# Cross-attention values: five rounded 128-row passes in place of plain float32 products of 96 rows

## The edit

The context and the value weights are each split into a rounded high part and a rest. The first 128 of the 192 channels take three passes (high by high, low by high, high by low). The last 64 channels of the context are laid twice over the 128 rows, against a weight tile with the high part in its upper 64 rows and the rest in its lower 64, so that two passes cover all four combinations. The split of the weights is made once, that of the context per batch in a new step `B.cs` at the head of the order. The keys still take the 96-row copy of the context.

```diff
-ORDER = ("A.n0 S.wo ...
+ORDER = ("B.cs A.n0 S.wo ...
...
+        c_f = sb("c_f", [P, KC, NK])
+        c_hi = sb("c_hi", [P, KC, NK], F32R)
+        c_lo = sb("c_lo", [P, KC, NK], F32R)
...
+        xv_raw = stage[0]
...
                 sp.dma_start(c_T[:], cT[b]).then_inc(ld_c, 16)
+                sp.dma_start(c_f[:], cF[b]).then_inc(ld_c, 16)
...
             sp.wait_ge(w_split, 4)
+            sp.dma_start(xv_raw, xwv.rearrange("p k n -> p (k n)")).then_inc(ld_xv, 16)
             sp.dma_start(PLAIN[0][1][:], PLAIN[0][0]).then_inc(ld_plain, 16)
...
                 elif fill in ("cv0", "cv1"):
                     n = int(fill[2])
-                    mm = product_f32(S[0:NK, 0, :], lambda k: c_T[:, k, :],
-                                     lambda k: w_xv[:, k, n * 512:(n + 1) * 512], range(KC))
+                    if n == 0:
+                        wait(pe, "pool_b", b, "c_lo")
+                        if not again:
+                            pe.wait_ge(xv_split, 3)
+
+                    cols = slice(n * 512, (n + 1) * 512)
+                    w_hi, w_lo, w_both = w_xv[0][:, 0, cols], w_xv[1][:, cols], w_xv[0][:, 1, cols]
+                    for i, (c, w) in enumerate(((c_hi[:, 0, :], w_hi), (c_lo[:, 0, :], w_hi), (c_hi[:, 0, :], w_lo),
+                                                (c_hi[:, 1, :], w_both), (c_lo[:, 1, :], w_both))):
+                        mm = nc.tensor.matmul(S[0:NK, 0, :], c, w, start=i == 0, stop=i == 4)
...
+                if fill == "cs":
+                    act.wait_ge(ld_c, 32 * b + 32)
+                    if again:
+                        wait(act, "pe_b", b - 1, "cv1")
+                    nc.scalar.copy(c_hi[:], c_f[:]).then_inc(s, 1)
...
             def output_weights():
+                act.wait_ge(ld_xv, 16)
+                nc.scalar.copy(w_xv[0][:].rearrange("p k n -> p (k n)"), xv_raw).then_inc(xv_split, 1)
...
             def output_weights():
+                dve.wait_ge(xv_split, 1)
+                nc.vector.tensor_tensor(w_xv[0][P // 2:P, 1, :], xv_raw[P // 2:P, H * DX:2 * H * DX],
+                                        w_xv[0][P // 2:P, 1, :].bitcast(F32), ALU.subtract).then_inc(xv_split, 1)
...
+                if fill == "cs":
+                    wait(pool, "act_b", b, "c_hi")
+                    nc.gpsimd.tensor_tensor(c_lo[:], c_f[:], c_hi[:].bitcast(F32), ALU.subtract).then_inc(sems["pool_b"], 1)
...
+            def values_lo():
+                pool.wait_ge(xv_split, 1)
+                nc.gpsimd.tensor_tensor(w_xv[1][:], xv_raw[:, 0:H * DX], w_xv[0][:, 0, :].bitcast(F32), ALU.subtract)\
+                    .then_inc(xv_split, 1)
...
+    def halves(w):
+
+        w = np.asarray(w)
+        return np.ascontiguousarray(np.stack([w[..., :P, :], np.concatenate([w[..., P:, :]] * 2, -2)], -2))
```

More of the change, by code:

```diff
@@ L44 @@
 R_ALL = R_MAX + 1
-ORDER = ("A.n0 S.wo A.n1 R.wo S.xn A.n2 R.xn B.cv0 C.x2t A.v X.x A.n3 C.ff B.x1t C.res A.n4 B.ck B.cq0 A.n5 "
+ORDER = ("B.cs A.n0 S.wo A.n1 R.wo S.xn A.n2 R.xn B.cv0 C.x2t A.v X.x A.n3 C.ff B.x1t C.res A.n4 B.ck B.cq0 A.n5 "
          "C.nrm B.cq1 A.mt B.n0 X.qk B.n1 A.s0 B.n2 A.s1 B.n3 A.s2 B.mt B.cv1 B.s0 A.o0 B.s1 A.s3 B.o0 A.s4 "
@@ L53 @@
 OFFSET = {"X": 2, "A": 1, "R": 0, "B": 0, "S": -1, "C": -1}
-NO_FILL = ("xn", "res", "nrm", "x", "h0", "h1", "h2", "h3")
+NO_FILL = ("cs", "xn", "res", "nrm", "x", "h0", "h1", "h2", "h3")
 BY_BANK = ("ck", "cq0", "cq1", "qk")
@@ L92 @@
     "pool_r": "veps rstd x1b".split(),
-    "act_b": steps_of("B", {"ck": "k_hi0 k_hi1", "x1t": "x_hi", "cq0": "q0_bank0 q0", "cq1": "q1_bank0 q1",
+    "act_b": steps_of("B", {"cs": "c_hi", "ck": "k_hi0 k_hi1", "x1t": "x_hi", "cq0": "q0_bank0 q0", "cq1": "q1_bank0 q1",
                             "cv0": "v0", "cv1": "v1", "mt": "mt",
@@ L99 @@
                             **{f"o{n}": f"turn{n} rec{n} den{n} out{n}" for n in range(4)}}),
-    "pool_b": [f"o_lo{n}" for n in range(4)],
+    "pool_b": steps_of("B", {"cs": "c_lo", **{f"h{n}": f"o_lo{n}" for n in range(4)}}),
     "dve_s": "add stat0 stat1 aggr0 aggr1 norm0 norm1".split(),
@@ L106, with build_layer @@
 }
-def build_layer(nc, xT, x, cT, wqT, wkT, wvT, woS, xwq, xwk, xwv, xwo, bo, fwT, fa1, fa2, fb,
+def build_layer(nc, xT, x, cT, cF, wqT, wkT, wvT, woS, xwq, xwk, xwv, xwo, bo, fwT, fa1, fa2, fb,
                 ident_in, mask_in, alibi_in, out):
@@ L135, in build_layer @@
         w_xk = sb("w_xk", [PC, KC, H * DX])
-        w_xv = sb("w_xv", [PC, KC, H * DX])
+        w_xv = [sb("w_xv_hi", [P, KC, H * DX], F32R), sb("w_xv_lo", [P, H * DX], F32R)]
         w_xo = pair("w_xo", [P, MX, D])
@@ L213, in build_layer @@
         ld_plain = sem("ld_plain")
+        ld_xv, xv_split = sem("ld_xv"), sem("xv_split")
         ld_w = [sem(f"ld_w{n}") for n in range(5)]
@@ L246, in wait_apart @@
                 eng.wait_ge(q, v)
-        PLAIN = [(woS, w_o), (xwk, w_xk), (xwv, w_xv)]
+        PLAIN = [(woS, w_o), (xwk, w_xk)]
         WEIGHTS = [(wqT, w_q, stage[0][:, 0:512]), (wkT, w_k, stage[0][:, 512:1024]), (wvT, w_v, stage[0][:, 1024:1536]),
@@ L535, in b_ @@
                 slot_free("B", fill, b)
-                if fill in ("ck", "cv0"):
-                    pe.wait_ge(ld_c, 16 * b + 16)
+                if fill == "ck":
+                    pe.wait_ge(ld_c, 32 * b + 32)
                     if not again:
@@ L734, in b_ @@
                 s = sems["act_b"]
-                if fill == "ck":
+                if fill == "cs":
[3 more added lines that the diff above has]
+                    nc.scalar.copy(c_hi[:], c_f[:]).then_inc(s, 1)
+                elif fill == "ck":
                     wait(act, "pe_b", b, "ck_bank0")
@@ L1063, in b_ @@
             def b_(fill, b, again):
-                if fill[0] == "h":
+                if fill == "cs":
+                    wait(pool, "act_b", b, "c_hi")
+                    nc.gpsimd.tensor_tensor(c_lo[:], c_f[:], c_hi[:].bitcast(F32), ALU.subtract).then_inc(sems["pool_b"], 1)
+                elif fill[0] == "h":
                     n = int(fill[1])
@@ L1087, in ones_rows @@
                 pool.wait_ge(set_dve, N_SET)
-            run_iterations(pool, {-1: ones_rows}, X=x_step, A=nothing, R=r_, B=b_, S=s_, C=c_)
+            def values_lo():
+                pool.wait_ge(xv_split, 1)
+                nc.gpsimd.tensor_tensor(w_xv[1][:], xv_raw[:, 0:H * DX], w_xv[0][:, 0, :].bitcast(F32), ALU.subtract)\
+                    .then_inc(xv_split, 1)
+            run_iterations(pool, {-1: ones_rows, 0: values_lo}, X=x_step, A=nothing, R=r_, B=b_, S=s_, C=c_)
 def kernel(x, ctx_768, L0_attn_Wq, L0_attn_Wk, L0_attn_Wv, L0_attn_Wo, L0_xattn_Wq, L0_xattn_Wk, L0_xattn_Wv,
@@ L1125 @@
         "cT": np.asarray(ctx_768).transpose(0, 2, 1).reshape(nb, KC, PC, NK).transpose(0, 2, 1, 3),
+        "cF": halves(np.asarray(ctx_768).transpose(0, 2, 1)),
         "wqT": rows(np.asarray(L0_attn_Wq).T), "wkT": rows(np.asarray(L0_attn_Wk).T), "wvT": rows(np.asarray(L0_attn_Wv).T),
         "woS": rows(wo.reshape(-1, D)),
-        "xwq": rows(L0_xattn_Wq), "xwk": rows(L0_xattn_Wk, PC), "xwv": rows(L0_xattn_Wv, PC),
+        "xwq": rows(L0_xattn_Wq), "xwk": rows(L0_xattn_Wk, PC), "xwv": halves(L0_xattn_Wv),
         "xwo": rows(xwo.reshape(-1, D)), "bo": np.asarray(L0_xattn_bo),
```

## What the kernel has to compute

```python
def _L0_xattn_ref(x, context, Wq, Wk, Wv, Wo, bo):
    q = (x @ Wq).reshape(B, Nq, h, dh)          # 16 heads of 64
    k = (context @ Wk).reshape(B, Nk, h, dh)
    v = (context @ Wv).reshape(B, Nk, h, dh)
    scores = jnp.einsum('bqhd,bkhd->bhqk', q, k) * scale
    attn = jax.nn.softmax(scores, axis=-1)
    out = jnp.einsum('bhqk,bkhd->bqhd', attn, v).reshape(B, Nq, h * dh)
    return out @ Wo + bo
...
x = _layernorm(x + _L0_attn_ref(x, ...))
x = _layernorm(x + _L0_xattn_ref(x, ctx_768, ...))
x = _layernorm(x + _L0_ffn_ref(x, ...))
```

## Baseline

| what | value |
|---|---|
| median of 3 runs | 965.21 us (964.54 to 967.6) |
| the profiled execution | 973.47 us, span 971.6 us |
| TensorE matmul busy | 869.9 us, 90% |
| VectorE busy | 632.2 us, 65% |
| ScalarE busy | 359.3 us, 37% |
| GpSimd busy | 173.8 us, 18% |
| mean granted TensorE clock | 0.948 |

### Its profile

The page is one execution under the profiler, slowest core; times in us unless marked ns, Lnnn a source line. Parts: engine busy times, 40 slices in busy tenths (PEclk is TensorE's granted clock), DMA queues, the critical chain, the costliest instruction groups (busy, mean ns, idle before and its releaser), DMA issues.

```text
span 971.6 us, 24029 instructions
## 1 busy us (share of the span) xinstructions
PE 869.9 (90%) x9168; PEld 682.6 (70%) x9168; DVE 632.2 (65%) x1182; ACT 359.3 (37%) x569; POOL 173.8 (18%) x198
## 2 busy tenths in 40 slices
PE   3478999999999999999999999999999999999874
PEld 3357677786868778786868778686868777775744
DVE  6326575676758676776758676775758676675542
ACT  2032424335252524344252524344252524334230
POOL 2001030212213030212213030212213030212111
PEclk9568898999999999999999999999999998998986
DMA  5640210304031220304030210303030210300000
GB/s 183 185 148 20 85 52 25 113 24 125 11 114 31 81 64 19 115 22 123 18 112 25 87 58 28 106 22 123 22 114 20 92 52 30 94 23 6 11 1 11
DMA packets 64304, 63.04 MB, mean 65 GB/s; under 512 B 9016, under 2 KB 60344, under 8 KB 63952
## 3 DMA queue, kind: packets, MB, share of 16 engines
q1 hardware_dynamic: 64272, 62.59, 20.8%
HBM read 41.31 MB, written 20.97 MB: 64 GB/s over the span
## 4 chain that ended last, share of the span: by engine, by line
issue 40%; PE 34%; DVE 14%; POOL 7%; ACT 2%; SPq 2%; DMA 1%; POOLq 0%; DVEq 0%; ACTq 0%
PE ps_B L407 15%; PE ps_B L434 6%; POOL cq_lo L1068 5%; PE ps_A L407 4%; DVE nmax L856 2%; DVE r L818 2%; PE ps_A L481 2%; PE ps_B L612 1%; DVE nmax_x L921 1%; PE ps_A L459 1%; SPq L320 1%; DVE h_f L967 1%; POOL rs L1041 1%; PE ps_B L637 1%; DVE mv L824 1%
## 5 line engine op out<-in xcount | busy, mean ns | idle before, releaser
L856 DVE TENSOR_REDUCE nmax<-ps_A 128x4 f32<-128x1024 f32 (+1 forms) x96 | 116.8, 1219 | 23.9 <-PE ps_A L459 21.6
L1068 POOL TENSOR_TENSOR cq_lo<-x,cq_hi 128x512 fp32r<-128x512 f32 x32 | 40.7, 1273 | 436.8 <-ACT cq_hi L768 436.8
L749 ACT COPY cv<-ps_B 120x512 f32<-120x512 f32 x32 | 18.8, 587 | 204.1 <-PE ps_B L434 204.1
L407 PE MATMUL ps_B<-w_xo_hi,cq_hi 128*128 128x256 f32 x256 | 74.5, 291 | 12.5 <-POOL cq_lo L1068 12.5
L863 DVE STREAM_TRANSPOSE turned<-ps_A 128x512 f32<-128x512 f32 x32 | 22.8, 712 | 95.6 <-PE ps_A L514 95.6
L779 ACT ACTIVATE p_x<-ps_B 120x1024 f32<-120x1024 f32 x64 | 65.5, 1025 | 40.9 <-PE ps_B L597 40.9
L612 PE MATMUL ps_B<-p_x,cv 120*32 120x256 f32 x1024 | 68.1, 383 | 12.1 <-DVE x L940 8.8
L459 PE MATMUL ps_A<-mask_b,ident_b 64*128 64x256 bf16 (+2 forms) x768 | 78.2, 282 | 0.0
L407 PE MATMUL ps_B<-x_hi,w_xq_hi 128*128 128x256 f32 x256 | 74.8, 292 | 0.0
L730 ACT ACTIVATE p_old<-ps_A 128x1024 f32<-128x1024 f32 x64 | 65.4, 1024 | 24.3 <-PE ps_A L459 24.2
L407 PE MATMUL ps_B<-w_xo_hi,cq_lo 128*128 128x256 f32 x256 | 72.7, 284 | 0.0
(11 more groups left out here) (140 smaller groups left out, 2217.5 us busy)
## 6 DMA issues: line engine op xcount, KB each, us to landing
q_st<-scr_q_hi SPq DMA_DIRECT2D x128, 64.0 KB, 2.1
k_st<-scr_k_hi SPq DMA_DIRECT2D x128, 64.0 KB, 2.1
x_T<-in_xT SPq DMA_DIRECT2D x16, 256.0 KB, 2.9
scr_q_hi<-q_hi SPq DMA_DIRECT2D x16, 256.0 KB, 3.1
scr_q_lo<-q_lo SPq DMA_DIRECT2D x16, 256.0 KB, 3.2
scr_k_hi<-k_hi SPq DMA_DIRECT2D x16, 256.0 KB, 3.4
scr_k_lo<-k_lo SPq DMA_DIRECT2D x16, 256.0 KB, 3.5
q_st<-scr_q_lo SPq DMA_DIRECT2D x64, 64.0 KB, 2.1
```

The source lines that it names most:

```text
L407: mm = nc.tensor.matmul(dst, lhs(a, k), rhs(c, k), start=(first and n == 0), stop=(last and n == 3 * len(ks) - 1))
L856: nc.vector.tensor_reduce(dst, src, AX.X, ALU.max, negate=True).then_inc(s, 1)
L1068: nc.gpsimd.tensor_tensor(lo, o_raw[n % 2][:], hi.bitcast(F32), ALU.subtract).then_inc(sems["pool_b"], 1)
```

## A guess before measuring

The prediction took TensorE to bound the kernel, busy 51.4 of 54 us a batch. About 0.6 us from half 1 over sixteen batches gave 9.7 us, half 0 next to nothing: 965.2 minus 9.7 is 955.5 us, range 950 to 961.

## On the chip

Run time went down by 0.79%.

| what | before | after |
|---|---|---|
| median of 20 runs each | 970.29 us (964.54 to 978.31) | 962.25 us (959.67 to 968.17) |
| ratio of the means | | 0.9921, 95% interval 0.9900 to 0.9943 |
| the profiled execution | 973.47 us, span 971.6 us | 965.13 us, span 963.3 us |
| mean granted clock in it | 0.948 | 0.946 |

The median fell by 8.04 us.

A forecast was written before the change was run, and what follows sets the result against it.

The forecast's parts named there:

- Each product should shorten by about 0.6 us: Value products of both halves on TensorE: five rounded passes replace the plain product, each about 0.6 us shorter; half 1 keeps it.
- 9.7 us were forecast: Whole loop: the 0.6 us kept on value half 1, over sixteen batches, gives 9.7 us.
- 0.24 us at most: Rounded passes of 512 columns on TensorE: estimated at 0.24 us at most each, from 256-column passes starting 0.12 us apart.
- the rival: Weight splits at the start delay score reductions, passes run no closer than 0.36 us; nothing saved, about 968 us; slower: 0.07.
- the 1.2 us forecast: Value half 1 on TensorE: five rounded passes take 1.2 us, against 1.81 us for the plain product.
- The later waits: Waits after value half 1: they hang on TensorE's own results and move with it, so the 0.6 us stays.
- The "54 us" of a batch: Steady-state loop: a batch takes 54 us, with the tensor engine busy for 51.4 of them.
- Half 0 gives next to nothing: Value half 0: the transposes behind it wait for VectorE's normalised rows, so a shorter product becomes idle time of TensorE.
- The start, "up to 1 us": Kernel start: a larger load and a split of the weights were allowed up to 1 us.
- 965.2 minus 9.7 is 955.5: Whole kernel: base time of 965.2 us less the loop gain of 9.7 us gives the forecast of 955.5 us.

## Review

### Why the prediction was right in its mechanism and off in its numbers

The main cause of the gain of 8.04 us (970.29 to 962.25, ratio 0.9921) is the second half of the values: its product stands on TensorE between the transposes of the score maxima and the scores, and five rounded passes bring the scores 0.56 us sooner. A batch at the full clock went from 54.40 to 53.85 us. With this half alone put back to the plain product, batches take 54.40 us again and the kernel 972.84 us, 1.0043 of before.

- **"Each product should shorten by about 0.6 us", and the gain of the second half is kept: right, slightly too large.** Measured is 0.55 us a batch, 16 x 0.55 = 8.8 us, where 9.7 us were forecast. The passes started 0.23 us apart, where 0.24 us at most was estimated from those of 256 columns (the rival, that they run no closer than 0.36 us, did not come true), but 0.32 us passed after the first and after the last. From the first pass to the scores it was 1.34 us and not the 1.2 us forecast; the first pass began 0.09 us sooner behind the transposes than the plain product had (0.14 against 0.23 us). The later waits did move along with TensorE, or the batch would not have kept the gain. The "54 us" of a batch was the length of the stretch that was read; the batch took 54.40 us, and no term of the sum hangs on it.
- **"Half 0 gives next to nothing": right.** The transposes behind the first half of the values start 1.86 us after its product did, before and after, as VectorE's normalised rows come no sooner; TensorE's wait for these rows grew from 4.8 to 11.6 us over the kernel. With this half alone put back to the plain product, a batch at the full clock took 53.84 us, the same as with both halves changed.
- **The start, "up to 1 us": not settled.** The first transposes of the maxima came at 107.92 us after, 106.20 us before, so 1.7 us later. Yet three more kernels with all the added loads and splits had them at 107.62 us (first half put back), 106.30 us (second half put back) and 105.66 us (wait filled), and the kernel before with the wait filled at 104.55 us. The pair with the wait filled differs by 1.1 us, close to what was allowed; one profile each can't tell 0 from 1.7 us.
- **"965.2 minus 9.7 is 955.5": this is the step that failed.** The base was the median of three runs, and the one profiled at 973.47 us stood beside them. Twenty runs have a median of 970.29 us. From there the forecast gain gives 960.6 us, 1.7 us below the 962.25 us measured; the range of 950 to 961 us was laid around a base that was 5 us low. Of the 6.75 us between 955.5 and 962.25 us, the base makes 5.1 and the gain taken too large 0.9; the rest, under 1 us, no run tells apart.
- **Left out altogether: the granted clock inside the loop.** I read one batch at clock 1.00 and took all for the same. Both kernels lose time when the clock falls after TensorE's wait for the score maxima. With that wait filled by five unused products, the kernel after went from 962.25 to 954.12 us, the kernel before from 969.8 to 963.19 us: filling it is worth 8.1 and 6.6 us. Not all of that is shown to be falls in the loop: between the profiles with and without the filling, the 13 full batches make 8.0 of 9.7 us after and 6.3 of 10.3 us before, and the rest lies in the start and the end. With the wait filled in both kernels the change is worth 9.07 us, with it left open 7.55 us (969.8 to 962.25), so the wait took some 1.5 us of the gain; that is no larger than the spread of these runs. The spread goes with the clock: the changed kernel took 959.67 us in its execution with a mean clock of 0.957, and 968.17 us in that with 0.943, the ends of its range in both.

The Trainium skill, TensorE: Matmul & The Clock Gate, section "Part 1: The HAM clock gate", lists two states of the clock, 1.2 and 2.4 GHz. The trace agrees: inside a fall of the kernel after (379.50 to 380.50 us) the clock stands at 0.50 of full speed, and values between, as 0.57 over 378.50 to 380.50 us, belong to stretches that hold an edge of a fall.

### What to carry to other kernels

Look at which result ends last behind each copy of a shortened step: of two equal products here, one gave its whole 0.55 us a batch and the other none, because VectorE's rows, which the next step on TensorE needs, arrived as the old product ended. Where runs of one kernel spread by over 1%, cut the loop into batches and read the granted clock of each before a forecast in absolute time is made; the batch at full clock told 53.85 from 54.40 us, where the times of whole runs overlap (959.67 to 968.17 against 964.54 to 978.31). A wait that looks free can be dear by what it does to the clock: five unused products in one wait of 0.68 us a batch made this kernel 8.1 us shorter.

### What the runs showed of the hardware that was not expected

- In the kernel after, a wait of TensorE of 0.68 us, behind one of 0.38 us, in 2 us of which it was busy for 1.45, was followed in five of 13 full batches by a fall of the clock from 2.4 to 1.2 GHz; filling the 0.68 us with five products that nobody reads took every such fall out of the full batches, and the kernel took 8.1 us less.
- The falls were not in every batch. In the profile after the change they came in every second one from 269.62 us on, in that of before in the first two and near its end, at the same step. In the kernel after every full batch had the two waits, and the one without a fall that was read closer had the same busy time ahead of the step. With the filled wait no full batch had one in either profile; behind them, where the work runs out, the clock still fell. Why one batch is hit and the next is not stays open.
- A fall did not always cost the same. It cost 1.5 us a batch in the kernel after (55.33 against 53.85 us) and about 3 us in the first two batches of before (57.2 and 57.6 us, against 54.16 and 54.32 us with the wait filled); there the second half of the values still ran as the plain product. Why the cost differs is not shown.
- Added work of 22.05 to about 22.4 us on ScalarE and 10.65 to 11.3 us on GpSimd a batch cost the loop nothing that shows: 53.85 us is 54.40 less the gain of the second half of the values.
